# A Strassen MoE kernel: pass-0 results added into a prefilled output, weight loads gated by x tiles, sums of T moved into down units

**Profile.** The page is one execution under the profiler, slowest core; times in us unless marked ns, Lnnn a source line. Parts: engine busy times, 40 slices in busy tenths (PEclk is TensorE's granted clock), DMA queues, the critical chain, the costliest instruction groups (busy, mean ns, idle before and its releaser), DMA issues.

```text
span 4950.2 us, 82185 instructions; the slowest of 8 cores (4891.5 to 4950.2 us)
## 1 busy us (share of the span) xinstructions
PE 4860.0 (98%) x22218; PEld 2196.9 (44%) x22416; DVE 3317.3 (67%) x5272; ACT 2105.2 (43%) x3480; POOL 2222.1 (45%) x2088
## 2 busy tenths in 40 slices
PE   7999999999999999999989999999999999999998
PEld 4444444444444444444433444444444444444443
DVE  3367667766766766776666667667667766766765
ACT  4344444444444444444433344444444444444443
POOL 0144444444444445444443444454444444445444
PEclk8899999999999999999988999999999999999998
DMA  5555555654655555455465445545444544554553
GB/s 132 124 80 92 90 86 81 94 89 78 99 86 81 90 90 88 80 94 89 78 145 123 79 77 99 90 78 94 88 86 84 94 86 78 99 89 79 92 90 107
DMA packets 86686, 455.14 MB, mean 92 GB/s; under 512 B 9584, under 2 KB 9584, under 8 KB 53360
## 3 DMA queue, kind: packets, MB, share of 16 engines
q0 software_dynamic: 74448, 406.88, 49.6%
q1 hardware_dynamic: 11808, 43.00, 2.5%
HBM read 839.91 MB, written 16.78 MB: 173 GB/s over the span
## 4 chain that ended last, share of the span: by engine, by line
PE 95%; DVE 2%; issue 1%; DMA 1%; POOL 0%; ACT 0%; SPq 0%; DVEq 0%; POOLq 0%; ACTq 0%
PE psum L622 92%; PE psum L538 1%; PE psum L570 1%; DMA xnT<-x 1%; DMA gu_sb<-x 0%; DVE tmp L462 0%; PE psum L556 0%; POOL h_sb L188 0%; PE psum L523 0%; DVE wd_sb L423 0%; DVE gu_sb L407 0%; DVE gu_sb L409 0%; DVE gu_sb L410 0%; DVE h_sb L483 0%; PE psum L541 0%
## 5 line engine op out<-in xcount | busy, mean ns | idle before, releaser
L462 DVE TENSOR_TENSOR tmp<-tmp,psum 128x512 f32<-128x512 f32 x2304 | 1525.2, 685 | 1029.6 <-PE psum L622 1018.6
L341 ACT ACTIVATE tmp<-psum 128x512 f32<-128x512 f32 x2304 | 1374.6, 597 | 1621.4 <-PE psum L622 1612.8
L622 PE MATMUL psum<-xnT,gu_sb 128*128 128x512 f16 x8192 | 1908.4, 381 | 1.4 <-ACT h_sb L308 1.4
L188 POOL TENSOR_TENSOR h_sb<-tmp 128x512 bf16<-128x512 f32 x768 | 969.4, 1272 | 1846.6 <-ACT tmp L350 1048.7
L622 PE MATMUL psum<-wd_sb,h_sb 128*128 128x512 bf16 x6976 | 1554.2, 382 | 14.7 <-DVE h_sb L480 2.6
L622 PE MATMUL psum<-x_sums,gu_sb 128*128 128x512 f16 x6144 | 1467.1, 382 | 30.4 <-DVE tmp L462 21.3
L622 PEld LDWEIGHTS psum<-xnT,gu_sb 128*128 128x128 bf16 x8192 | 805.1, 98 | 980.1 <-issue 50.1
L206 POOL TENSOR_TENSOR g_sb<-g_sb,tmp 128x512 f32<-128x512 f32 x744 | 919.3, 1267 | 606.7 <-DVE tmp L462 606.7
L622 PEld LDWEIGHTS psum<-wd_sb,h_sb 128*128 128x128 bf16 x7168 | 705.3, 98 | 863.9 <-issue 60.4
L622 PEld LDWEIGHTS psum<-x_sums,gu_sb 128*128 128x128 bf16 x6144 | 599.7, 98 | 781.7 <-issue 101.8
L350 ACT ACTIVATE tmp<-tmp 128x512 f32<-128x512 f32 x768 | 483.9, 630 | 967.5 <-DVE tmp L462 967.5
(11 more groups left out here) (71 smaller groups left out, 1050.8 us busy)
## 6 DMA issues: line engine op xcount, KB each, us to landing
gu_sb<-wgu POOLq DMA_DIRECT2D x256, 1024.0 KB, 10.3
wd_sb<-wd POOLq DMA_DIRECT2D x256, 512.0 KB, 11.9
gu_sb<-x SPq DMA_DIRECT2D x22, 512.0 KB, 5.3
s_spill<-h_sb SPq DMA_DIRECT2D x16, 512.0 KB, 2.6
out<-g_sb SPq DMA_DIRECT2D x16, 512.0 KB, 3.7
xnT<-s_spill SPq DMA_DIRECT2D x12, 512.0 KB, 7.9
xnT<-x SPq DMA_DIRECT2D x12, 512.0 KB, 8.8
wd_sb<-wiT POOLq DMA_DIRECT2D x4, 512.0 KB, 18.5
```

The lines of the kernel that those rows point to most:

```text
L188: g.tensor_tensor(m.H(blk, n), m.tmp[:, tg, :], m.tmp[:, tu, :], op=ALU.mult).then_inc(m.s_pl, 1)
L341: a.activation(m.tmp[:, 2 * i + x, :], bank(k, x), AF.Copy).then_inc(m.s_sn, 1)
L462: v.tensor_tensor(t, t, bank(k, x), op=ALU.add).then_inc(m.s_c, 1)
L622: inst = p.matmul(out, lhs, rhs, start=(start and kt == 0), stop=(kt == 3), skip_group_check=True)
```

**Starting point.**

| | before |
|---|---|
| median of 3 runs | 4924.95 us |
| the profiled execution | 4951.25 us |
| its span on the slowest core (core 2) | 4950.2 us |
| spans of cores 0 to 3 | 4927.6 to 4950.2 us, granted clock 0.98 to 0.987 |
| spans of cores 4 to 7 | 4891.5 to 4896.5 us, granted clock 0.994 to 0.996 |
| PE busy | 4860.0 us (98%) |
| VectorE, ScalarE, GpSimd busy | 67%, 43%, 45% |
| chain that ended last, share of PE | 95% |

**Task.**

```python
# x: (2, 8192, 1024) f32
xn = layernorm(x)
v = xn @ wi.T                                   # 8 heads of 128
s = (fixed Gaussian probs per head @ v) @ wo.T
acc = 0
for e in range(8):                              # experts, no router
    acc += (silu(xn @ Wg[e]) * (xn @ Wu[e])) @ Wd[e]     # 1024 -> 4096 -> 1024
return x + s * silu(acc)
```

**Patch.**

1. The turn. `out` is filled with x by DRAM-to-DRAM copies, one of 128 rows each four units, during pass 0. At the turn only s is loaded (not s and x), into four places (before: two places for s and x); the product s * silu(g) is sent by GpSimd's queue with an adding DMA. The pass-1 tiles are still finished with s and x on chip.
2. The start. The first quarter of wi is issued first on GpSimd's queue; each further quarter waits for an x tile; wo waits for the 17th normalized tile. The order of the first v tiles is by quarters, in six PSUM banks. The tables of the probabilities are made after the last transposes, not ahead of the ninth, and a dummy Sqrt loads ScalarE's table early.
3. The end. In the last D unit GpSimd adds `tmp` into `g_sb` ahead of VectorE's addition from PSUM, not behind it. Two tiles (before: one) are finished ahead of the last unit; the last three stores go in halves.
4. VectorE's sums T of two of a chunk's four U units are made at the start of the D units; the second half of Wd's sums of the last chunk is made at the start of its last U unit.

```diff
-for _f, (_after, _who) in enumerate([(_k, "V"), (_k, "V"), (_k + 1, "V"), (_k + 1, "G"),
-                                     (_k + 2, "G"), (_k + 3, "G"), (_k + 4, "V"), (_k + 4, "G")]):
+for _f, (_after, _who, _send) in enumerate([(_k, "V", _k + 1), (_k, "V", _k + 1), (_k + 1, "V", _k + 2),
+                                            (_k + 1, "G", _k + 1), (_k + 2, "G", _k + 2), (_k + 3, "G", _k + 3),
+                                            (_k + 4, "G", _k + 4), (_k + 4, "V", _k + 4)]):
...
-V_ORDER = [("T", 0), ("T", 1), ("V", 0, 0, 0), ("T", 2), ("V", 1, 0, 0), ("T", 3), ("V", 2, 0, 0), ("V", 3, 0, 0)]
-V_ORDER += [("V", _i, 0, 1) for _i in range(4)] + [("T", 4)] + [("V", _i, 1, None) for _i in range(4)]
-V_ORDER += [("T", 5)]
+V_ORDER = [("T", 0), ("T", 1), ("V", 0, 0, 0), ("T", 2), ("V", 1, 0, 0), ("V", 2, 0, 0)]
+V_ORDER += [("V", _i, 0, 1) for _i in range(3)] + [("V", _i, 1, 0) for _i in range(3)]
+V_ORDER += [("T", 3), ("V", 3, 0, None)] + [("V", _i, 1, 1) for _i in range(3)]
+V_ORDER += [("T", 4), ("V", 3, 1, None), ("T", 5)]
...
 def pool_program(nc, m):
     g = nc.gpsimd
+    g.dma_start(m.wiT[:, 0, :, :], m.wi_h[0]).then_inc(m.s_wi[0], 16)
...
-    for iq in range(4):
-        g.dma_start(m.wiT[:, iq, :, :], m.wi_h[iq]).then_inc(m.s_wi[iq], 16)
...
-    g.wait_ge(m.s_xn, 10)
+    for iq in range(1, 4):
+        g.wait_ge(m.s_x[iq - 1], 16)
+        g.dma_start(m.wiT[:, iq, :, :], m.wi_h[iq]).then_inc(m.s_wi[iq], 16)
+    g.wait_ge(m.s_xn, NT - 1)
     g.dma_start(m.woT[:, :, :], m.wo_h[:, :, :]).then_inc(m.s_wo, 16)
...
+    def send(f):
...
+        g.dma_start(m.out_h[r0:r0 + 128, :], m.g_sb[:, t, :], accum_op=ALU.add).then_inc(m.s_out[f % 4], 16)
...
 def sync_program(nc, m):
...
+    for t in range(8):
+        s.wait_ge(m.s_pr, 14 * (20 + 4 * t))
+        s.dma_start(m.out_h[128 * t:128 * (t + 1), :],
+                    m.x_h[HALO + 128 * t:HALO + 128 * (t + 1), :]).then_inc(m.s_pre, 16)
...
-    load(0)
-    load(1)
-    for f in range(F1):
-        store(f)
-        load(f + 2)
...
+        if 4 <= f < F1:
+            s.wait_ge(m.s_out[f - 4], 16)
...
+        s.dma_start(m.sf(f), m.s_h[r0:r0 + 128, :]).then_inc(m.s_fl[m.place(f)], 16)
+        if f >= F1:
+            s.dma_start(m.xf(f), m.x_h[HALO + r0:HALO + r0 + 128, :]).then_inc(m.s_fl[m.place(f)], 16)
...
 def act_program(nc, m):
...
-        if item == ("T", 8):
-            tables()
...
+            if i == NT - 1:
+                table(0)
+                table(1)
...
 def dve_program(nc, m):
...
         if k == LAST:
             final_sums(F1)
+            final_sums(F1 + 1)
+        if unit == ("U", NP - 1, NQ - 1, GPC - 1):
+            wd_sums(chunk(unit), 1)
+        if unit[0] == "D" and GPC * chunk(unit) + 5 + unit[3] < NP * NG:
+
+            gu_sums(GPC * chunk(unit) + 5 + unit[3])
...
+                if k < LAST:
+                    t = m.tmp[:, 2 * i + x, :]
+                    v.wait_ge(m.s_sn, 6 * k + 2 * i + x + 1)
+                else:
+                    th, dh = C_BLOCKS[i]
+                    t = m.g_sb[:, 4 * th + 2 * unit[3] + x, 512 * dh:512 * (dh + 1)]
+                    v.wait_ge(m.s_pl, N_PL[k] + 2 * i + x + 1)
...
-            if k > LAST - 3 and unit[3] >= 2:
-                wd_sums(chunk(unit), unit[3] - 2)
...
-            if n + 2 < NP * NG:
+            if n + 2 < NP * NG and (n == 0 or unit[3] in (1, 2)):
                 gu_sums(n + 2)
-            if unit[3] >= 2 and k <= LAST - 3:
+            if unit[3] == 2 or unit[3] == 3 and chunk(unit) + 1 < NP * NQ:
                 wd_sums(chunk(unit), unit[3] - 2)
...
 def pe_program(nc, m):
...
-    p.wait_ge(m.s_se, NM)
     for k, unit in enumerate(UNITS):
...
-                elif i == 1 and k:
+                elif i == 1 and k == 0:
+                    p.wait_ge(m.s_se, NM)
+                elif i == 1:
                     p.wait_ge(m.s_c, 6 * (k - 1) + 5 + x)
```

More of the change, by code:

```diff
@@ L46 @@
             ("a", S1, T1, False), ("c", A22, T4, False), ("a", S4, B22, False)]
+C_BLOCKS = ((0, 0), (1, 1), (1, 0))
 GPC = 4
@@ L98 @@
     V_ORDER.append(("V", _i, 1, None))
+V_BANK, V_FREE = {}, {}
+_last = [_t[1:3] for _t in V_ORDER if _t[0] == "V" and _t[3] != 0]
+for _t in V_ORDER:
+    if _t[0] == "V" and _t[1:3] not in V_BANK:
+        _n = len(V_BANK)
+        V_FREE[_t[1:3]] = _last.index(list(V_BANK)[_n - 6]) + 1 if _n >= 6 else 0
+        V_BANK[_t[1:3]] = _n % 6
 class Mem:
@@ L158, in pool_program, with final_product @@
     load_gu(3)
-    def final_sums(f):
-        ps, t, _, _, who = FINALS[f]
-        g.wait_ge(m.s_fl[m.place(f)], 32 * m.uses(f))
+    def final_product(f):
+        t = FINALS[f][1]
+        g.wait_ge(m.s_fl[m.place(f)], m.landed(f))
         for dh in range(2):
@@ L166, in final_sums, with final_sum @@
             y = m.g_sb[:, t, cols]
[L167 to L172, removed]
+            g.wait_ge(m.s_fs, 2 * f + dh + 1)
+            g.tensor_tensor(y, y, m.sf(f)[:, cols], op=ALU.mult).then_inc(m.s_fg, 1)
+    def send(f):
+        ps, t, _, _, who, _ = FINALS[f]
+        r0 = 1024 * ps + 128 * t
+        if f == 0:
+            g.wait_ge(m.s_pre, 16 * 8)
+        if who == "G":
+            g.wait_ge(m.s_fg, N_FG[f])
+        else:
+            g.wait_ge(m.s_fv, N_FV[f])
+        g.dma_start(m.out_h[r0:r0 + 128, :], m.g_sb[:, t, :], accum_op=ALU.add).then_inc(m.s_out[f % 4], 16)
+    def final_sum(f):
+        t = FINALS[f][1]
+        g.wait_ge(m.s_fl[m.place(f)], m.landed(f))
+        for dh in range(2):
+            cols = slice(512 * dh, 512 * (dh + 1))
+            y = m.g_sb[:, t, cols]
+            g.wait_ge(m.s_fv, N_FV[f] - 1 + dh)
             g.tensor_tensor(y, y, m.xf(f)[:, cols], op=ALU.add).then_inc(m.s_fg, 1)
     for k, unit in enumerate(UNITS):
-        if k == LAST:
-            final_sums(F1)
         if unit[0] == "U":
@@ L194, in pool_program @@
             if first and unit[1]:
-                for b in range(2):
-                    g.wait_ge(m.s_out[b], 16 * (2 * unit[3] + 2))
-            for i, (th, dh) in enumerate(((0, 0), (1, 1), (1, 0))):
+                for b in range(4):
+                    g.wait_ge(m.s_out[b], 16 * (unit[3] + 1))
+            for i, (th, dh) in enumerate(C_BLOCKS):
                 for x in range(2):
                     y = m.g_sb[:, 4 * th + 2 * unit[3] + x, 512 * dh:512 * (dh + 1)]
-                    g.wait_ge(m.s_c, 6 * k + 2 * i + x + 1)
+                    if k == LAST:
+                        g.wait_ge(m.s_sn, 6 * k + 2 * i + x + 1)
+                    else:
+                        g.wait_ge(m.s_c, 6 * k + 2 * i + x + 1)
                     if first:
@@ L209, in pool_program @@
                 load_wd(chunk(unit) + 1)
-        for f in finals_after(k, "G"):
-            if f != F1:
-                final_sums(f)
+        for f, t in enumerate(FINALS):
+            if t[3] == k and t[4] == "G":
+                final_product(f)
+            elif t[3] == k and t[4] == "VG":
+                final_sum(f)
+            if t[5] == k:
+                send(f)
 def sync_program(nc, m):
@@ L223, in sync_program @@
         s.dma_start(m.s_h[128 * t:128 * (t + 1), :], m.s_st(t)).then_inc(m.s_sst[t % 4], 16)
[L225 to L237, removed]
@@ L239, in sync_program @@
     for b in range(4):
         s.wait_ge(m.s_sst[b], 16 * (NM // 4))
+    for t in range(8):
+        s.wait_ge(m.s_pr, 14 * (20 + 4 * t))
+        s.dma_start(m.out_h[128 * t:128 * (t + 1), :],
+                    m.x_h[HALO + 128 * t:HALO + 128 * (t + 1), :]).then_inc(m.s_pre, 16)
     s.wait_ge(m.s_pr, 14 * (AT["U", 0, NQ - 1, GPC - 1] + 1))
-    load(0)
-    load(1)
-    for f in range(F1):
-        store(f)
-        load(f + 2)
-    for f in range(F1 + 2, 16):
-        s.wait_ge(m.s_pr, 14 * (AT["U", NP - 1, NQ - 1, min(f - F1 - 2, GPC - 1)] + 1))
-        load(f)
@@ L250, in sync_program @@
[L250 to L253, removed]
+    for f in range(16):
+        r0 = 1024 * FINALS[f][0] + 128 * FINALS[f][1]
+        if 4 <= f < F1:
+            s.wait_ge(m.s_out[f - 4], 16)
+        elif f == F1:
+            for b in range(4):
+                s.wait_ge(m.s_out[b], 32)
+        elif f >= F1 + 2:
+            s.wait_ge(m.s_pr, 14 * (AT["U", NP - 1, NQ - 1, min(f - F1 - 2, GPC - 1)] + 1))
+        s.dma_start(m.sf(f), m.s_h[r0:r0 + 128, :]).then_inc(m.s_fl[m.place(f)], 16)
+        if f >= F1:
+            s.dma_start(m.xf(f), m.x_h[HALO + r0:HALO + r0 + 128, :]).then_inc(m.s_fl[m.place(f)], 16)
@@ new lines, in store @@
+    def store(f, halves):
+        ps, t, _, _, who, _ = FINALS[f]
+        r0 = 1024 * ps + 128 * t
+        for i in range(halves):
+            cols = slice(D // halves * i, D // halves * (i + 1))
+            if "G" in who:
+                s.wait_ge(m.s_fg, N_FG[f] - (halves - 1 - i))
+            else:
+                s.wait_ge(m.s_fv, N_FV[f] - (halves - 1 - i))
+            s.dma_start(m.out_h[r0:r0 + 128, cols], m.g_sb[:, t, cols]).then_inc(m.s_out[4], 16)
```

(112 more changed lines are left out.)

6 lines of the change are left out of this document (3 added, 3 removed).

**Estimate beforehand.** The prediction took TensorE to have no gaps to speak of in the feed-forward part, leaving turn, start and end to win: 20 (turn) + 12 (clock) + 8 (start) + 3 (end) = 43 us, from 4925 to 4882 us, range 4856 to 4908.

**Outcome.** The kernel now needs 1.0% less time.

The changed kernel takes 4871.55 us (median of 5 runs, 4846.0 to 4901.39) against 4924.95 us; the ratio is 0.9897, 95% interval 0.9849 to 0.9945. The predicted time was 4882 us.

A forecast was written before the change was run, and what follows sets the result against it.

The forecast's parts named there:

- the term that was put at nothing: Feed-forward part: moving T sums between units should by itself move nothing, as VectorE has idle time in both kinds of unit.
- The turn, 20 us forecast: Turn: TensorE loses 24 us; dropping x loads, doubling the places and GpSimd sending results should win back 20 us.
- The fear that the adding transfers would hold up GpSimd: Turn: adding transfers hold GpSimd's queue, stalling some 15 us more; 8 us come back elsewhere, about 4935 us; chance of slower 0.03.
- The clock, 12 us forecast: Behind the turn's stall: clock 0.81 for at least 100 us costs 19 us; without the stall, 12 us should return.
- The start, 8 us forecast: Start: TensorE misses 6.1 and 3.3 us; loading x ahead of most of wi and later tables should give 8 us.
- The end, 2 or 3 us forecast: End: one GpSimd step off the last chain and two tiles finished earlier should give 2 or 3 us.

**Why the prediction was right in its time and wrong in its reasons.**

The measured 4871.55 us lies 10 us under the predicted 4882 us, and part of that closeness is luck: two of its terms missed by more than 10 us, one too low (21 us) and one too high (12 us), and largely cancelled. Times below are of runs in which no core's mean granted clock was under 0.993, unless said otherwise: 4899.34 us for the kernel before and 4846.0 us for the changed one. The turn is the end of pass 0, where eight tiles must be finished before `g_sb` may be overwritten.

**The main cause of the gain is the term that was put at nothing.** The prediction said that TensorE has no gaps to speak of in the feed-forward part and that VectorE has idle time in all units, so that moving VectorE's T sums from two of a chunk's four gate and up units into the down units would move nothing. That move alone, in the kernel before, takes 21 us off (4878.38 against 4899.34 us), and putting the sums back in the changed kernel costs 22 us (4867.8 against 4846.0 us): 40% of the 53 us, the largest part. VectorE is busy 67% of the span, but in two gate and up units in a row its round, with T sums and Wd's sums in it, was 12.67 us (1.5 us of it waits of its own) against TensorE's 12.08 us, and it fell behind until TensorE waited for a bank of PSUM, about 0.2 us once a chunk. Over 64 chunks that is 13 to 14 us; at the turn, where VectorE also makes the sums of x, it was 5 to 7 us more. The step failed because the profile was read as a mean: PE was busy 98%, and between 280 and 2400 us the list of waits held 6 of them, 1.9 us in all. The count of weight loads in 1200 us, 5543 against 5560, showed it.

**The turn, 20 us forecast, is 15 to 16 us by itself.** The mechanism was right: the two places and the loads of x and s held it, and the new turn alone (output filled with x ahead, s alone loaded into four places, adding sends) takes 15 us off (4884.3 against 4899.34 us). The term was sized too high since the round trip only got shorter. With four places for eight tiles, the fifth load of s still waits for the first send to land (17.28 us) and takes 13.30 us itself, and TensorE stands still for 11.0 us. Together with the T sums moved, the window of the turn gains 23.7 us on core 4. The fear that the adding transfers would hold up GpSimd did not come true as a net loss. Whether the adding is what makes the send slow is open: two kernels with plain writes in its place ran with all clocks at 0.93 to 0.94 and settle nothing.

**The clock, 12 us forecast, gave nothing where it was looked for.** The prediction took the granted clock of 0.81 that stood behind the stall at the turn as a consequence of the stall, on all cores of the die. Only cores 2 and 3 had it (until 2760 us); cores 0, 1 and 4 to 7 had the same stall before and no 0.81 behind it (cores 4 to 7: mean clock 0.994 to 0.996). In the changed kernel four of five runs have a dip of that kind; the one that was profiled has it on cores 2 and 3 from the start until about 363 us and on cores 0 and 1 over the last 190 us before the last matmul. The change is worth 53.3 us between runs without a dip and 53.4 us between the medians, of which the changed kernel's has one and the other, by its time, too; so no gain is left for a dip avoided. What the stall did bring, on every core, was the lower level of 0.50 for some microseconds at each long wait. There the changed kernel saves about 6 us on core 4, an estimate from its busy time per weight load (267.71 us for 1196 loads against 285.42 us for 1306), and they are already in the turn's 23.7 us.

**The start, 8 us forecast, is 10 to 12 us.** On core 4 the feed-forward part starts 10.6 us earlier (164.84 against 175.41 us), and the new start alone takes 12.3 us off in its one run without a dip. The prediction added up 9.4 us of gaps in two windows of one core. TensorE's waits ahead of the feed-forward part fell from 27.1 to 19.6 us on core 4, among them one of 1.43 us just ahead of its first product, which is gone; the other 3 us were not traced, but a stretch at clock 0.50 near 66 us is gone too.

**The end, 2 or 3 us forecast, is about 3 us.** Nothing isolates it. On core 4 the wait ahead of the last down unit's matmuls fell from 2.98 to 0.74 us, and from the end of the last matmul to the end of the span it took 17.9 us before (4875.31 to 4893.2) and 16.9 us after (4825.35 to 4842.2). The rows are of the kernel before and then of the changed one:

```profile
4851.19 24.12 PE L622 MATMUL psum<-wd_sb,h_sb 128*128 128x512 bf16 x109 [2.98 <-DVE wd_sb L425]
```

```profile
4802.74 22.61 PE L691 MATMUL psum<-wd_sb,h_sb 128*128 128x512 bf16 x104 [0.74 <-DVE h_sb L555]
```

By stretches of core 4 the sum closes: 11 us at the start, 14 us of pace outside the turn, 23 us at the turn and 3 us at the end are the 51.0 us by which it ended earlier. By parts it closes nearly, 21 + 15 + 12 + 3 = 51 of 53 us, but each of these rests on one to three runs. Averaged over all cores with a mean clock of 0.993 or more, the T sums alone give 19.1 us, the turn alone 14.1 and the start alone 9.9, of 51.7 us for the whole change; the other 8.6 us are the end and what the parts give only together.

**What to carry to other kernels.**

An engine that is busy 67% on average can be the bottleneck of two units in a row: set its round per unit beside the unit's time on the bottleneck engine, in the heaviest place, and look whether its instructions run back to back there. To find tenths of a microsecond that repeat, count the bottleneck engine's instructions in a long window at full clock and compare the time of one with that of an unbroken stretch. Count weight loads for it, and check an odd distance between matmuls against them: here a missing matmul record looked like a wait of 0.2 us. When a gap and a lower clock stand side by side, look at a core that had the gap and kept its clock before a gain from the clock is added to the sum.

**What the runs showed of the hardware.**

In most of the executions compared here the dips of the granted clock come by pairs of neighbouring cores. In the changed kernel's run of 4870.18 us only cores 4 and 5 were low (0.991; 4866.5 and 4869.1 us, the others 4837.7 to 4843.1 us), in that of 4871.97 us only cores 6 and 7. Such a dip costs some 25 us: 4870.18 to 4871.97 us against 4846.0, and 4917.52 to 4925.28 against 4899.34 us for the kernel before. Longer ones cost more: core 3 of the changed kernel's profiled execution, at 0.81 until 363 us, ended 58 us behind core 4. Inside a dip the records show 0.81 for 84 to 340 us, at the start, the turn or the end. But a whole die can fall too: in one execution of the kernel before (5889.43 us) cores 0 to 3 had mean clocks of 0.811 to 0.813 and cores 4 to 7 of 0.994 to 0.996.

The page "TensorE: Matmul & The Clock Gate" of the Trainium skill, section "Seeing it yourself", tells of a limiter that brings a whole die to 13/16 of the clock once three of its cores run dense matmuls, and holds it while the load lasts. The level agrees (0.81), and the execution of 5889.43 us agrees in extent for one of its dies. The executions with short dips do not: two cores of four fell, for a short part of a load that was dense on all eight throughout.

The other fall is to 0.50, and every core shows it at its long waits: on core 4 of the kernel before at 2567 to 2573 us, in and behind a wait of 6.6 us, on that of the changed kernel at 2544 to 2557 us, in and behind a wait of 11.0 us.

An adding DMA of 512 KB from GpSimd took 14.2 us to land at the turn (median of core 4; 7.8 to 20.0), while SyncE's plain ones at the end of the same kernel took 2.7 us (median). The adding ones were issued among 1 MB weight loads, so the two figures do not give the price of the adding.
